# A second value bank in the attention half, and a few chunks of h kept in fp32 in the feed-forward half

### Which function is being tuned?

```python
def attn(x, W, b):
    q, k, v = split(einsum('bsd,fd->bsf', x, W) + b, 3)
    attn = einsum('bik,bjk->bij', q, k) / 128
    return einsum('bij,bjk->bik', softmax(attn, axis=1), v)

def ternary_linear(x, w):
    alpha = mean(abs(w))
    w_t = sign(w) * (abs(w) > 0.5 * alpha)
    return einsum('bsd,fd->bsf', x / (rms(x) + 1e-8), w_t)

x = x + attn(layernorm(x), W, b)
x = x + ternary_linear(gelu(ternary_linear(layernorm(x), w_up)), w_down)
```

### Which lines change?

The values of odd steps go to the bank `psQ` in place of `psV`, so that the values of a step wait for the split of two steps before, not of one. The row maxima `nmax` move from `psQ` to SBUF. In steps 9 and 12 one chunk of h, and in step 15 two, aren't split: the GELU writes fp32 into `h_whole`, and PE multiplies fp32 by fp32 with a new fp32 copy `tern_whole` of half of the down weights, which POOL makes; the squares of these chunks go to a third column block, so the mask `block_diag` and the reads of the diagonal grow to 96 columns there. In step 15 the order of PE's and DVE's last work is new. Lines with `...` are left out.

```diff
+        h_whole = sb("h_whole", [P, 2, 2, TOKENS])
...
-        nmax = psQ[:, 8:8 + TILES]
+        nmax = sb("nmax", [P, TILES])
...
+        def value_bank(n):
+            return psV if n % 2 == 0 else psQ[:, :].rearrange("p (t d) -> p t d", t=TILES)
+
+        split_chunks = [{A_END + 1: 3, A_END + 4: 3, B_END - 1: 2}.get(s, FC) for s in range(B_END)]
...
             def gelu(s, c):
-                act.wait_ge(up_done, 4 * (s - A_END) + c + 1)
-                nc.scalar.activation(psS[c][:, :], psS[c][:, :], ACT.Gelu, scale=1.0 / S_N).then_inc(gelu_done, 1)
+                g = s - A_END
+                act.wait_ge(up_done, 4 * g + c + 1)
+                out = psS[c][:, :]
+                if c >= split_chunks[s]:
+                    if g >= 2:
+                        act.wait_ge(down_done, g - 1)
+                    out = h_whole[:, s % 2, c - 2, :]
+                nc.scalar.activation(out, psS[c][:, :], ACT.Gelu, scale=1.0 / S_N).then_inc(gelu_done, 1)
...
-                h_head(s, 2)
-                h_head(s, 3)
+                for c in range(2, split_chunks[s]):
+                    h_head(s, c)
...
             def halve_ternary():
                 pool.wait_ge(tern_ready, 2)
-                nc.gpsimd.tensor_scalar(tern_half[:, :], tern[:, 1, :], 0.5, 1.0, ALU.mult,
-                                        ALU.mult).then_inc(half_ready, 1)
+                nc.gpsimd.tensor_scalar(tern_half[:, :], tern[:, 1, :], 0.5, 1.0, ALU.mult, ALU.mult)
+                nc.gpsimd.tensor_scalar(tern_whole[:, :, :], tern[:, 1, 2 * P:].rearrange("p (c d) -> p c d", c=2), 0.5,
+                                        1.0, ALU.mult, ALU.mult).then_inc(half_ready, 1)
...
+                n = square_columns(s)
                 for t in range(TILES):
                     last = nc.vector.scalar_tensor_tensor(
-                        out=on_diag[:, t, :], in0=psQ[:, t * 2 * BLOCK:(t + 1) * 2 * BLOCK], scalar=S_H**-2 / F,
-                        in1=block_diag[:, :], op0=ALU.mult, op1=ALU.mult, accum_out=meansq[:, t:t + 1])
+                        out=on_diag[:, t, 0:n], in0=psQ[:, t * SQ:t * SQ + n], scalar=S_H**-2 / F,
+                        in1=block_diag[:, 0:n], op0=ALU.mult, op1=ALU.mult, accum_out=meansq[:, t:t + 1])
...
-            h_rest(A_END + 1, 3)
+            if split_chunks[A_END + 1] == FC:
+                h_rest(A_END + 1, 3)
...
-                h_rest(s, 3)
+                if split_chunks[s] == FC:
+                    h_rest(s, 3)
...
+            mean_square(B_END - 2)
             h_rest(B_END - 1, 0)
             h_rest(B_END - 1, 1)
-            mean_square(B_END - 2)
-            h_rest(B_END - 1, 2)
-            h_rest(B_END - 1, 3)
             rms_reciprocal(B_END - 2)
...
             def project_values(n):
-                if n == 1:
+                if n == 2:
                     pe.wait_ge(vs_ready, 1)
-                elif n >= 2:
-                    pe.wait_ge(vlo_ready, splits(n - 1))
+                elif n >= 3:
+                    pe.wait_ge(vlo_ready, splits(n - 2))
...
             def block_squares(bank, slot, s, c, t):
...
+                    if c < n:
+                        last = nc.tensor.matmul(bank[rows, col:col + 2 * BLOCK], h_hi[:, s % 2, c, tok],
+                                                h_both[:, s % 2, c, :, tok], ...)
+                    else:
+                        last = nc.tensor.matmul(bank[rows, col + 2 * BLOCK:col + SQ], h_whole[:, s % 2, c - 2, tok],
+                                                h_whole[:, s % 2, c - 2, tok], ...)
...
             def project_down(s):
...
+                    for c in range(n, FC):
+                        last = nc.tensor.matmul(out[:, t, :], h_whole[:, s % 2, c - 2, t * P:(t + 1) * P],
+                                                tern_whole[:, c - 2, :], start=False, stop=(c == FC - 1))
...
                 project_down(s - 1)
-            last_sum_squares(0, (2, 3))
-            for c in range(1, FC):
-                last_sum_squares(c, range(TILES))
-            project_down(B_END - 1)
+            last_whole_squares()
+
+            pe.wait_ge(x3_ready, GROUPS - 2)
+            last_down_whole(0)
+            last_split_squares()
+            last_down_split(0)
+            for t in range(1, TILES):
+                last_down_whole(t)
+                last_down_split(t)
```

More of the change, by code:

```diff
@@ L105, in build @@
         tern_half = sb("tern_half", [P, F], F16)
+        tern_whole = sb("tern_whole", [P, 2, P])
         bn = sb("bn", [P, 4, TILES, 6])
@@ L134, in build @@
         h_both = sb("h_both", [P, 2, FC, 2, TOKENS], F16)
+        h_whole = sb("h_whole", [P, 2, 2, TOKENS])
         h_hi, h_lo = h_both[:, :, :, 0, :], h_both[:, :, :, 1, :]
-        on_diag = sb("on_diag", [P, TILES, 2 * BLOCK])
-        block_diag = sb("block_diag", [P, 2 * BLOCK])
+        SQ = 3 * BLOCK
+        on_diag = sb("on_diag", [P, TILES, SQ])
+        block_diag = sb("block_diag", [P, SQ])
         meansq = sb("meansq", [P, TILES])
@@ L270, in xn_pool_count, with splits_of_h, square_columns @@
             return sum(1 for m in range(n + 1) if pool_tiles(m))
+        def value_bank(n):
+            return psV if n % 2 == 0 else psQ[:, :].rearrange("p (t d) -> p t d", t=TILES)
+        split_chunks = [{A_END + 1: 3, A_END + 4: 3, B_END - 1: 2}.get(s, FC) for s in range(B_END)]
+        LAST_SPLIT = split_chunks[B_END - 1]
+        def splits_of_h(s):
+            return sum(split_chunks[A_END:s + 1])
+        def square_columns(s):
+            return SQ if split_chunks[s] < FC else 2 * BLOCK
         def down_bank(s):
@@ L277, in key_bank @@
             return psO[:, :, :].rearrange("p t d -> p (t d)") if n < 2 else psT[:, :]
-        last_gram = [psT, psS[0], psS[1], psQ]
+        last_gram = [psT, psS[3], psQ, psS[0]]
         last_down = [psO, psS[2][:, :].rearrange("p (t d) -> p t d", t=TILES)]
@@ L387, in v_head @@
                 for t in range(P_SPLIT):
-                    nc.scalar.activation(v_hi[:, s % 2, t, :], psV[:, t, :], ACT.Copy, scale=rsums[:, t:t + 1])
-                nc.scalar.activation(v_s[:, s % 2, P_SPLIT, :], psV[:, P_SPLIT, :], ACT.Copy,
+                    nc.scalar.activation(v_hi[:, s % 2, t, :], value_bank(s)[:, t, :], ACT.Copy, scale=rsums[:, t:t + 1])
+                nc.scalar.activation(v_s[:, s % 2, P_SPLIT, :], value_bank(s)[:, P_SPLIT, :], ACT.Copy,
                                      scale=rsums[:, P_SPLIT:TILES]).then_inc(vhi_ready, 1)
             def gelu(s, c):
-                act.wait_ge(up_done, 4 * (s - A_END) + c + 1)
-                nc.scalar.activation(psS[c][:, :], psS[c][:, :], ACT.Gelu, scale=1.0 / S_N).then_inc(gelu_done, 1)
+                g = s - A_END
[6 more added lines that the diff above has]
+                nc.scalar.activation(out, psS[c][:, :], ACT.Gelu, scale=1.0 / S_N).then_inc(gelu_done, 1)
             def h_head(s, c):
@@ L753, in divide_values @@
                 nc.vector.scalar_tensor_tensor(
-                    out=v_s[:, s % 2, :, :], in0=psV[:, :, :], scalar=S_V * S_P / (S_N * S_W),
+                    out=v_s[:, s % 2, :, :], in0=value_bank(s)[:, :, :], scalar=S_V * S_P / (S_N * S_W),
                     in1=rsums[:, :].unsqueeze(2).to_broadcast([P, TILES, D]),
@@ L761, in v_rest @@
                 for t in range(P_SPLIT):
-                    last = nc.vector.scalar_tensor_tensor(out=v_lo[:, s % 2, t, :], in0=psV[:, t, :],
+                    last = nc.vector.scalar_tensor_tensor(out=v_lo[:, s % 2, t, :], in0=value_bank(s)[:, t, :],
                                                           scalar=rsums[:, t:t + 1], in1=v_hi[:, s % 2, t, :],
@@ L782, in h_rest @@
                 g = s - A_END
-                dve.wait_ge(hhi_ready, 4 * g + c + 1)
+                dve.wait_ge(hhi_ready, splits_of_h(s - 1) + c + 1)
                 if g >= 2:
@@ L822, in last_mean_square @@
                     last = nc.vector.scalar_tensor_tensor(
-                        out=on_diag[:, t, :], in0=last_gram[t][:, 0:2 * BLOCK], scalar=S_H**-2 / F,
+                        out=on_diag[:, t, :], in0=last_gram[t][:, 0:SQ], scalar=S_H**-2 / F,
                         in1=block_diag[:, :], op0=ALU.mult, op1=ALU.mult, accum_out=last_meansq[:, t:t + 1])
@@ L849, in block_mask @@
                 nc.vector.tensor_copy(block_diag[:, BLOCK:2 * BLOCK], block_diag[:, 0:BLOCK])
+                nc.vector.tensor_scalar(block_diag[:, 2 * BLOCK:SQ], block_diag[:, 0:BLOCK], S_H**2, None, ALU.mult)
             nc.vector.memset(part[:, :], 0.0)
@@ L1054, in project_values @@
             def project_values(n):
-                if n == 1:
+                if n == 2:
                     pe.wait_ge(vs_ready, 1)
-                elif n >= 2:
-                    pe.wait_ge(vlo_ready, splits(n - 1))
+                elif n >= 3:
+                    pe.wait_ge(vlo_ready, splits(n - 2))
+                out = value_bank(n)
                 for t in range(TILES):
```

(77 more changed lines are left out.)

### Where does the old version spend its time?

How to read it: one execution, slowest core, us unless ns; L and a number is a source line. 1 busy time by engine, 2 the same in 40 slices (tenths; PEclk the granted TensorE clock), 3 DMA queues, 4 the chain that set the end, 5 groups by cost and what they waited for, 6 DMA issues and landing times.

```text
span 121.9 us, 3965 instructions
## 1 busy us (share of the span) xinstructions
PE 110.3 (90%) x1467; PEld 76.2 (62%) x1467; DVE 110.9 (91%) x427; ACT 93.0 (76%) x214; POOL 87.2 (72%) x147
## 2 busy tenths in 40 slices
PE   4899999999999999999999987999598989699770
PEld 1264457949769487694876955595467657383760
DVE  2899999889799997999979999899999999899992
ACT  4436893988979989799797997959477989499600
POOL 2186708979799697998999959798989547803340
PEclk9999999999999999999999999999999999999997
DMA  3996000000000000000000000000202022020204
GB/s 92 276 318 239 3 0 5 0 0 3 5 0 0 0 8 0 0 3 0 5 0 0 0 0 0 5 0 5 91 5 86 5 86 83 8 86 8 91 18 155
DMA packets 3186, 5.16 MB, mean 42 GB/s; under 512 B 480, under 2 KB 1120, under 8 KB 3168
## 3 DMA queue, kind: packets, MB, share of 16 engines
q1 hardware_dynamic: 2880, 4.79, 11.8%
q10 hardware_dynamic: 288, 0.13, 0.4%
HBM read 2.82 MB, written 2.10 MB: 40 GB/s over the span
## 4 chain that ended last, share of the span: by engine, by line
DVE 36%; ACT 19%; POOL 17%; issue 16%; PE 8%; DMA 2%; DVEq 0%; POOLq 0%
ACT prob L376 14%; DVE psQ L735 7%; POOL xn L505 5%; DVE h_both L786 5%; POOL root L493 4%; POOL rms L527 3%; DVE v_lo L762 3%; DVE xT_lo L711 3%; DMA x<-in_x 2%; ACT p_hi L382 2%; DVE x L813 2%; ACT xT_hi L361 2%; PE psS L1011 2%; DVE x L769 2%; DVE bn L680 2%
## 5 line engine op out<-in xcount | busy, mean ns | idle before, releaser
L505 POOL TENSOR_SCALAR xn<-x,nmean,rstd 128x128 f32<-128x128 f32 x58 | 26.0, 462 | 4.3 <-DVE rstd L779 3.7
L376 ACT ACTIVATE prob<-psS,nbias,scl 128x512 f32<-128x512 f32 x32 | 24.6, 775 | 2.1 <-DVE nbias L740 2.0
L511 POOL TENSOR_TENSOR p_lo<-prob,p_hi 128x512 f16<-128x512 f32 x18 | 20.8, 1160 | 3.6 <-ACT p_hi L382 3.6
L735 DVE TENSOR_REDUCE psQ<-psS 128x1 f32<-128x512 f32 x32 | 21.2, 687 | 0.0
L786 DVE SCALAR_TENSOR_TENSOR h_both<-h_both,psS 128x512 f16<-128x512 f16 x32 | 20.5, 678 | 0.1
L395 ACT ACTIVATE psS<-psS 128x512 f32<-128x512 f32 x32 | 17.9, 591 | 1.3 <-PE psS L1135 1.2
L402 ACT ACTIVATE h_both<-psS 128x512 f16<-128x512 f32 x32 | 17.6, 616 | 0.0
L493 POOL TENSOR_TENSOR root<-mv,p_half 128x8 f32<-128x8 f32 x8 | 13.1, 1642 | 0.7
L1134 PE MATMUL psS<-xT_hi,tern 128*128 128x512 f16 x32 | 12.2, 382 | 1.3 <-DVE h_both L786 1.3
L1098 PE MATMUL psO<-v_hi,p_hi 128*128 128x128 f16 x72 | 13.3, 219 | 0.0
L1099 PE MATMUL psO<-v_lo,p_hi 128*128 128x128 f16 x72 | 13.3, 219 | 0.0
(11 more groups left out here) (173 smaller groups left out, 316.3 us busy)
## 6 DMA issues: line engine op xcount, KB each, us to landing
x<-in_x SPq DMA_DIRECT2D x7, 256.0 KB, 5.8
out<-x SPq DMA_DIRECT2D x7, 256.0 KB, 2.1
ffn_w<-in_w_up_t SPq DMA_DIRECT2D x1, 256.0 KB, 4.3
ffn_w<-in_w_down_t SPq DMA_DIRECT2D x1, 256.0 KB, 4.7
out<-x SPq DMA_DIRECT2D x2, 128.0 KB, 1.7
w_nat<-in_w SPq DMA_DIRECT2D x1, 192.0 KB, 3.0
x<-in_x ACTq DMA_DIRECT2D x1, 128.0 KB, 3.0
x<-in_x SPq DMA_DIRECT2D x1, 128.0 KB, 2.8
```

Source lines behind the costliest of these rows:

```text
L376: nc.scalar.activation(prob[:, s % 2, j, :], psS[j][:, :], ACT.Exp, bias=nbias[:, j:j + 1], scale=scl[:, EXP_SCALE:EXP_SCALE + 1], accum_o ...
L505: last = nc.gpsimd.tensor_scalar(xn[:, n % 2, t * D:(t + 1) * D], x[:, n % GROUPS, t * D:(t + 1) * D], nmean[:, u, t:t + 1], rstd[:, u, t: ...
L511: nc.gpsimd.tensor_tensor(p_lo[:, s % 2, j, :], prob[:, s % 2, j, :], p_hi[:, s % 2, j, :], ALU.subtract).then_inc(plo_pool, 1)
L735: nc.vector.tensor_reduce(nmax[:, j:j + 1], psS[j][:, :], AX.X, ALU.max, negate=True).then_inc(max_done, 1)
```

### How long did it take before?

| | |
|---|---|
| Time, median of 3 runs | 123.79 us (123.53 to 123.94) |
| Time of the profiled execution | 124.06 us |
| Its span | 121.9 us |
| PE busy | 110.3 us (90%) |
| DVE busy | 110.9 us (91%) |
| ACT busy | 93.0 us (76%) |
| POOL busy | 87.2 us (72%) |
| Chain that ended last, by engine | DVE 36%, ACT 19%, POOL 17%, issue 16%, PE 8% |
| Granted PE clock, mean | 0.993 |

### What was expected?

The prediction took attention as bound by a loop over ACT and DVE, feed-forward by DVE with POOL close behind early on. Its terms, 0.4 + 0.1 + 0.4 = 0.9 us off 123.79, gave 122.9 us, range 121.9 to 124.0.

### What happened to the run time?

The kernel now needs 1.8% more time.

The changed kernel took 125.88 us (median of 4 runs, 125.75 to 126.22), the kernel before on the same chip 123.80 us. The ratio is 1.0175, with a 95% interval of 1.0148 to 1.0201: slower by 2.1 us. The profiled execution took 125.88 us with a span of 124.1 us, 2.2 us more than before; the granted clock was 1.0 (before 0.993), so it isn't the clock.

A forecast was written before the change was run, and what follows sets the result against it.

The forecast's parts named there:

- the first term of the sum: Attention half: the bias instruction reading row maxima from SBUF saves 0.06 us in each of some seven steps, 0.4 us off.
- The change's strongest way to lose: Feed-forward half: copy delays all early steps, step 9 gives nothing, fp32 squares hold the last group: about 124.4 us; slower 0.14.
- The second value bank: Attention half: PE's 2.9 us wait before the values is mostly off the path, so the bank brings almost nothing.
- The copy of the down weights: Early feed-forward half: one more POOL instruction behind `tern_half`, estimated at 0.5 us on the chain.
- Step 9: Feed-forward half: one rest less on DVE, minus wider diagonal reads, 0.5 us net off, counted as cancelling the copy.
- Step 12: Feed-forward half: most of 0.5 us ends as DVE's wait for POOL's root of step 15; 0.1 us off counted.
- The end: Last feed-forward work: DVE is through 1.3 us earlier, but PE's fp32 squares and down products become the limit; 0.4 us off.
- the feed-forward part: Feed-forward half: copy and step 9 cancel, step 12 gives 0.1 us and the end 0.4 us: 0.5 us off.

### Why was the prediction wrong?

**The main cause.** Moving the row maxima from PSUM to SBUF made the bias instruction of the softmax wait for GpSimd. It is the instruction that the first two exponentials of a step wait for, with the other two behind them on ScalarE, and in four attention steps it took 0.80 to 0.84 us in place of 0.22, ending 0.03 us after GpSimd's 1.16 us subtraction of the probabilities. In the kernel before the same subtraction ran over the bias that read PSUM, and the bias took its 0.22 us. Each of these steps grew from 7.67 to about 8.23 us, 2.28 us in all. With that one line alone changed, the kernel before took 126.06 us against 123.49 (ratio 1.0213, 1.0180 to 1.0247). With the two-column instruction split into two of one column, and the rest of the change kept, the kernel took 124.22 us, a ratio of 1.0054. With the maxima in SBUF and GpSimd's subtraction moved ahead of its small norm instructions, the two-column bias took 0.23 us in all four steps; that kernel still took 125.99 us (124.05 for the kernel before on the same chip), as GpSimd's norm of the next group then came late.

The Trainium skill, page "SBUF — State Buffer", section "Who interferes with whom", says that a `tensor_scalar` of VectorE which enters a two-port mode contends with GpSimd for a shared pair of SBUF ports, and that the one that comes later blocks fully. The trace agrees: the bias ended 0.02 to 0.03 us behind the subtraction in all eight long instances, four in the changed kernel and four in the one with the maxima alone in SBUF. It doesn't agree beside every GpSimd instruction, and the measurement decides there: a bias that began 0.40 us into a comparison of 1.56 us took 0.30 us and ended 0.86 us before the comparison did. The Trainium skill's page "VectorE: DVE Perf Modes", section "Mode 2×_2P — use both read ports for one tensor", asks for SBUF operands and an outermost non-unit dimension that is even, or odd and equal in source and destination. The trace agrees for the two-column forms, of which the one that read PSUM wasn't held (0.22 us) and the one in SBUF was; the form of one column, which has no such dimension, wasn't held either (0.34 us for the pair). That the mode itself is what makes the difference is argued from the page, and shown by the runs only as far as these three forms go.

**The step that failed** is the first term of the sum: "0.06 us in each of some seven steps, I take 0.4 us off". The price of a small instruction on SBUF was read from the last division of the kernel, a reciprocal of 0.17 us, beside which GpSimd ran only a small power (kernel before):

```profile
117.16 1.36 POOL L571 TENSOR_TENSOR last_rms<-last_meansq,p_half 128x2 f32<-128x2 f32 x2 [1.22 <-DVE on_diag L822]
```

In the attention loop GpSimd is busy 6.6 of 7.6 us, and it is its subtraction that runs when the bias comes. The term came out at 2.28 us more, not 0.4 us less. Even unheld, the SBUF form took 0.23 us and no less than from PSUM. The change's strongest way to lose, as the prediction put it (the copy of the weights and the fp32 squares), wasn't what lost the time, though the copy did stay on the path and step 9 gave little back.

**The second value bank** was forecast to bring almost nothing, and that held: PE's 2.9 us of waiting for the values' rests vanished, and with the bias held in both kernels the steps with and without the bank differ by 0.02 us at most. The loop runs over ScalarE and VectorE, and PE isn't in it: between 25 and 66 us the chain that ended last passes through PE in neither kernel. But it is this bank that made the maxima move, as it takes the space in PSUM where they lay: the change paid 2.28 us to end a wait that wasn't on the chain.

**The copy of the down weights** was forecast at 0.5 us on the path and cost 0.37, its own duration: the mechanism held.

**Step 9** was forecast to give 0.5 us; it gave 0.07. VectorE had one rest less, but its next division by the root of the squares came only 0.22 us earlier, and VectorE waited 0.24 us for it: GpSimd's chain of norm, roots and the root of the squares, from 81.54 to 86.80 us with no gap over 0.1 us, set the time. From there to the same division of the next step VectorE then took 0.15 us more (5.50 against 5.35), as it read the wider diagonal in 0.70 us in place of 0.58. The prediction saw GpSimd "close behind" and charged nothing for it in the sum. Lines of GpSimd's chain in the changed kernel:

```profile
81.54 1.74 POOL xn L531 x4
...
83.90 1.64 POOL root L519
...
86.59 0.21 POOL rmsd L558
```

**Step 12** was forecast at 0.1 us, since VectorE would only wait for GpSimd's root of step 15. It gave 0.02. VectorE now waited 0.22 us for GpSimd's root of the squares and 0.32 us for the root of step 15, where in the kernel before it waited for neither. Changed kernel:

```profile
102.92 0.18 DVE L833 RECIPROCAL rrms<-rmsd 128x4 f32<-128x4 f32 x1 [0.22 <-POOL rmsd L558]
...
105.17 0.16 DVE L803 TENSOR_REDUCE den<-root 128x4 f32<-128x8 f32 x1 [0.32 <-POOL root L519]
```

**The end** was forecast at 0.4 us and gave 0.29: fewer rests on VectorE, but VectorE then waits 0.6 us for PE's squares. So the feed-forward part sums to about zero (0.37 less 0.07, 0.02 and 0.29) where the prediction had 0.5 us off, and with the attention half put back the kernel took 123.80 us against 123.49, a ratio of 1.0010 (0.9974 to 1.0046).

### What carries over to other kernels?

Before a small operand of a VectorE instruction moves from PSUM to SBUF, look at what GpSimd runs at that moment: an instruction whose input and output both lie in SBUF, as the two-column one here, can be held to the end of a GpSimd instruction, and no semaphore or wait in the profile names it. The sign is one line whose maximum is far above its median, with ends that coincide with the other engine's. And when a busy engine is relieved, ask which other engine is as busy in that stretch: here GpSimd took over at once, and one rest less on VectorE, forecast at 0.5 us, gave 0.07.

### What did the runs show of the hardware that wasn't expected?

- A VectorE `tensor_scalar` of 128x2 fp32, SBUF to SBUF, was held up to 0.6 us beside GpSimd's 128x512 subtraction of two SBUF operands; two instructions of 128x1 beside the same subtraction took 0.34 us together and weren't held.
- It isn't the subtraction alone that holds it: beside one of GpSimd's norm instructions, a `tensor_scalar` of 128x128, a bias of the changed kernel took 0.33 us and ended at 20.62 us, 0.02 us after it.

```profile
20.15 0.45 POOL L531 TENSOR_SCALAR xn<-x,nmean,rstd 128x128 f32<-128x128 f32 x1
20.29 0.33 DVE L767 TENSOR_SCALAR nbias<-nmax,scl 128x2 f32<-128x2 f32 x1
```

- Not every GpSimd instruction holds it to its end. Beside a comparison of 128x512 that ran to 23.00 us the bias of the changed kernel took 0.30 us and ended at 22.14 us:

```profile
21.44 1.56 POOL L542 TENSOR_SCALAR t_lt<-ffn_w,scl 128x512 f16<-128x512 f32 x1
21.84 0.30 DVE L767 TENSOR_SCALAR nbias<-nmax,scl 128x2 f32<-128x2 f32 x1
```

- Beside GpSimd's powers it took its 0.23 us: with the maxima alone in SBUF, beside a power of 128x8 that ran from 55.11 us for 1.64 us, the same bias began at 55.12 us; with GpSimd's order changed as well, beside a power of 128x4 (29.28 us for 1.06 us) one began at 30.06 us.
- The reduction that writes the maxima wasn't held in any run: 675 ns on average with its output in SBUF (changed kernel), 687 ns in PSUM (kernel before), and none over 0.70 us.
